# Reordering the operand splits, gates and low-rank split of a two-layer block kernel

**Profiler page.** The page is one execution under the profiler, slowest core; times in us unless marked ns, Lnnn a source line. Parts: engine busy times, 40 slices in busy tenths (PEclk is TensorE's granted clock), DMA queues, the critical chain, the costliest instruction groups (busy, mean ns, idle before and its releaser), DMA issues.

```text
span 503.9 us, 8309 instructions
## 1 busy us (share of the span) xinstructions
PE 499.1 (99%) x2981; PEld 467.7 (93%) x2981; DVE 347.9 (69%) x824; ACT 130.4 (26%) x272; POOL 142.0 (28%) x122
## 2 busy tenths in 40 slices
PE   8999999999999999999999999999999999999997
PEld 8999999999999999999999899999999999999986
DVE  3966988857766685776897975665747566574753
ACT  4732334212233122331252321210212111111200
POOL 1000010003443142431205462441516244152620
PEclk9999999999999999999999999999999999999999
DMA  8845204428476574657899752433425233340212
GB/s 317 320 144 166 91 1 148 157 89 262 163 245 195 196 231 171 197 184 268 273 410 339 298 168 87 145 102 126 130 69 161 85 129 103 134 138 19 103 47 84
DMA packets 41125, 84.34 MB, mean 167 GB/s; under 512 B 3803, under 2 KB 24667, under 8 KB 41084
## 3 DMA queue, kind: packets, MB, share of 16 engines
q1 hardware_dynamic: 31884, 61.16, 36.6%
q10 hardware_dynamic: 9200, 22.65, 12.3%
HBM read 58.82 MB, written 24.97 MB: 166 GB/s over the span
## 4 chain that ended last, share of the span: by engine, by line
PE 98%; DMA 1%; DVE 1%; issue 0%; ACT 0%; DVEq 0%
PE b_p L1265 10%; PE b_x L1283 7%; PE b_x L1286 7%; PE b_x L1285 7%; PE b_m L1231 6%; PE b_p L1266 5%; PE b_y L1285 5%; PE b_y L1286 5%; PE b_y L1283 5%; PE b_m L1241 3%; PE b_w L1283 2%; PE b_z L1285 2%; PE b_w L1285 2%; PE b_z L1286 2%; PE b_z L1283 2%; PE b_w L1286 2%
## 5 line engine op out<-in xcount | busy, mean ns | idle before, releaser
L566 ACT CAST a_hi<-mixed 128x512 fp32r<-128x512 f32 x63 | 38.1, 620 | 167.4 <-DVE mixed L870 88.3
L1265 PE MATMUL b_p<-wp,a_hi 128*128 128x464 f32 (+1 forms) x224 | 72.5, 377 | 0.0
L512 POOL TENSOR_TENSOR xs<-xs,mixw_sb 128x464 f32<-128x464 f32 (+1 forms) x28 | 36.3, 1307 | 115.2 <-DMA xs<-x_scratch 81.5
L1266 PE MATMUL b_p<-wp,a_lo 128*128 128x232 f32 (+1 forms) x224 | 60.0, 268 | 0.0
L882 DVE TENSOR_TENSOR s_lo<-mixed,s_hi 128x512 fp32r<-128x512 f32 x56 | 45.4, 834 | 20.5 <-ACT s_hi L578 20.5
L578 ACT CAST s_hi<-mixed 128x512 fp32r<-128x512 f32 x56 | 34.7, 621 | 77.3 <-POOL mixed L484 41.2
L875 DVE TENSOR_TENSOR a_lo<-mixed,a_hi 128x512 fp32r<-128x512 f32 x63 | 47.4, 779 | 9.4 <-ACT a_hi L566 8.8
L484 POOL TENSOR_TENSOR mixed<-mixed 128x512 f32<-128x512 f32 x13 | 17.6, 1353 | 120.9 <-DVE a_lo L875 120.9
L976 DVE TENSOR_TENSOR xs<-b_x,xs 128x464 f32<-128x464 f32 (+1 forms) x54 | 33.5, 620 | 22.9 <-PE b_x L1286 20.0
L1265 PEld LDWEIGHTS b_p<-wp,a_hi 128*128 128x128 f32 x224 | 42.0, 188 | 4.7
L1266 PEld LDWEIGHTS b_p<-wp,a_lo 128*128 128x128 f32 x224 | 42.7, 191 | 0.2
(11 more groups left out here) (260 smaller groups left out, 1210.0 us busy)
## 6 DMA issues: line engine op xcount, KB each, us to landing
blk<-x_scratch SPq DMA_DIRECT2D x16, 512.0 KB, 3.3
blk<-in_xblk SPq DMA_DIRECT2D x14, 516.0 KB, 3.9
xs<-in_x SPq DMA_DIRECT2D x16, 296.0 KB, 3.6
x_scratch<-xs SPq DMA_DIRECT2D x16, 296.0 KB, 4.5
w_raw<-in_wcat SPq DMA_DIRECT2D x8, 546.0 KB, 8.3
xs<-x_scratch SPq DMA_DIRECT2D x14, 280.0 KB, 3.2
out_dram<-xs SPq DMA_DIRECT2D x14, 280.0 KB, 2.5
praw<-in_wcat ACTq DMA_DIRECT2D x8, 464.0 KB, 6.1
```

The source lines that it names most:

```text
L512: pool.tensor_tensor(x_rows, x_rows, bbase[:, a:b], ALU.add).then_inc(x_biased[q], 1)
L566: act.copy(a_hi[:, op, :, :], mixed[:, op, :, :]).then_inc(ahi_done[op], 1)
L1265: pe.matmul(both, x_hi, wp[:, k, :, 0:PLAIN[l]], start=(k == 0), stop=False, skip_group_check=True)
L1266: ins = pe.matmul(dst, x_lo, wp_hi[:, k, 0:PLAIN[l]], start=False, stop=(k == NCH - 1), skip_group_check=True)
```

**Timings so far.**

| what | value |
|---|---|
| time, median of 3 runs | 506.58 us (505.61 to 508.07) |
| profiled execution: time, span | 505.61 us, 503.9 us |
| TensorE matmuls busy | 499.1 us (99%) |
| TensorE weight loads busy | 467.7 us (93%) |
| VectorE busy | 347.9 us (69%) |
| ScalarE busy | 130.4 us (26%) |
| GpSimd busy | 142.0 us (28%) |
| chain that ended last | PE 98%; DMA 1%; DVE 1% |
| granted TensorE clock | full in all slices |
| first low-rank matmul of pair 8 (L1316, b_z) in the chain | starts at 284.31 us |

**Computes.**

```python
x = x + L0_ffn(L0_cond(x, cond))   # out = h W' + b + softmax-gated choice of ranks 8,16,32,64
x = x + L1_ffn(L1_cond(x, cond))   # out = h W' + b + sum over 8 experts of sparsemax weight * (h A_e) B_e
```

**Change tried.** On ScalarE the cast of S4 goes ahead of the first gate's exponential; on VectorE the splits of S2 and S4 go ahead of the first gate. In pair 2 the `split_ut` of the first tile moves behind the splits of the sums and the first mixture sum. In pair 7 the splits of A21 and A22 go ahead of the addition from `b_x` (`fin21`). In pair 8 the casts and splits of the low-rank matrix move behind the second `split_ut`, and the load of the weight slot B22 goes ahead of two waits and the load of `lb`. No operation is added or removed.

```diff
--- before.py
+++ after.py
@@ -718,9 +718,8 @@
                 prepares = PREP_FIRST <= g <= PREP_LAST
                 if g > FULL:
                     split_s(S2, g)
+                    split_s(S4, g)
                 gate_exp(2 * g)
-                if g > FULL:
-                    split_s(S4, g)
                 if g == AGG_PAIR:
                     place_kernels(0)
                 if prepares:
@@ -732,10 +731,10 @@
                 if g == PAIRS - 1:
                     load_slot(B11, P1)
                 if g == PAIRS:
+                    load_slot(B22, P3)
                     act.wait_ge(c12_done, PAIRS)
                     act.wait_ge(c22_done, PAIRS)
                     act.dma_start(lb_raw[:, :], bcat1).then_inc(lb_loaded, 16)
-                    load_slot(B22, P3)
                     load_slot(T3, P7)
                 split_ut(2 * g)
                 if g < LAST:
@@ -745,8 +744,6 @@
                     prep_split(1, g)
                 if g == PAIRS - 1:
                     load_slot(B21, P2)
-                if g == PAIRS:
-                    split_rank()
                 if g < LAST:
                     split_a(A12, g + 1)
                 split_ut(2 * g + 1)
@@ -760,6 +757,7 @@
                     load_slot(T1, P5)
                     split_slot(B21)
                 if g == PAIRS:
+                    split_rank()
                     split_slot(B22)
                 if prepares:
                     prep_store(g)
@@ -1134,13 +1132,12 @@
                 take(b_x, 0, g, took_p1)
 
             for g in range(FULL, LAST + 1):
-                gate(2 * g)
                 if g > FULL:
                     split_s(S2, g)
                     split_s(S4, g)
+                gate(2 * g)
                 gate(2 * g + 1)
                 if g == FULL:
-                    split_ut(2 * g)
                     for i in S_ORDER:
                         split_s(i, g)
                 if g != PAIRS:
@@ -1149,13 +1146,12 @@
                     split_ut(2 * g)
                 if g < LAST:
                     sum_mix(2 * g + 2, 0)
-                if g not in (FULL, PAIRS - 1):
+                if g != PAIRS - 1:
                     split_ut(2 * g)
                 if g < LAST:
                     sum_mix(2 * g + 2, 1)
                 if g == PAIRS:
                     take_first(g)
-                    split_rank()
                 if g < LAST:
                     split_a(A11, g + 1)
                     split_a(A12, g + 1)
@@ -1192,15 +1189,13 @@
                 dve.wait_ge(c21_done, g + 1)
                 take(b_w, 2, g, took_w)
                 take_plain(1, g)
-                if g < LAST and g != PAIRS - 1:
+                if g < LAST:
                     split_a(A21, g + 1)
                     split_a(A22, g + 1)
                 dve.wait_ge(p_done[P7], made(g))
                 dve.wait_ge(took_w, made(g))
                 take(b_x, 2, g, fin21)
                 if g == PAIRS - 1:
-                    split_a(A21, g + 1)
-                    split_a(A22, g + 1)
                     split_slot(B21, 1)
                 if g < LAST:
                     split_s(S1, g + 1)
```

**After the run.** Run time went up by 0.62%.

The changed kernel took 509.27 us (median of 7 runs, 508.79 to 509.94), the kernel before 505.83 us beside it (7 runs, 505.36 to 508.07). The ratio is 1.0062, with a 95% interval of 1.0049 to 1.0076: a small loss, but clear of noise. The profiled executions have spans of 507.7 and 503.9 us, a difference of 3.8 us: that of before was one of its quicker ones.

What follows compares the result with a forecast made beforehand. The prediction took TensorE to bound the kernel, busy 499.1 of 503.9 us. Its terms, 0.9 + 0.5 + 0.5 + 0.8 = 2.7 us on 506.58, gave 509.3 us, range 507.3 to 511.2.

Steps and rivals of the forecast that it cites:

- Reordering can't gain since TensorE has hardly a gap: Whole kernel: no work is removed, so a gain could only come from gaps in TensorE, and hardly any were found.
- The way to a gain that the forecast allowed: Pairs 7 and 8: earlier GpSimd sums, less VectorE contention, only the existing stall goes; 506.2 us; chance of faster 0.04.
- Pair 2, 0.9 us: Pair 2, second turn: the split it waits for moves behind the sum ending near 97.4; cost about 0.9 us.
- Steady pairs lose nothing: Steady pairs: the gate chain starts 1 to 2 us later but had some 3 us of slack; nothing lost.
- Pair 7 loses 0.5 us at its gates: Pair 7, near the layer change: loses about 0.5 us in the same way as the gate of pair 8.
- Pair 8's gate loses 0.9 us: Pair 8: gate ends near 276.0, TensorE wants it at 275.15; 0.9 us, before about 0.4 comes back.
- The 0.4 us that was to come back: Pair 8, TensorE's next turn after the gate wait: a stall of about 0.4 us there goes.
- The low-rank split in pair 8 loses 0.8 us: Pair 8: behind two operand splits it ends near 285.6, its matmul would come at 284.8; about 0.8 us.

**Why the time came out as forecast, and which terms did not.**

**The main cause, shown.** TensorE was the bottleneck at 99% busy with nearly no gap, so a pure reordering of VectorE and ScalarE could do little but open gaps, and it did: the time rose from 505.83 to 509.27 us, and between the profiled executions by 3.8 us, in six waits, each at one place in one pair. The gaps below are read from the start of the same TensorE instruction in two traces; a turn is TensorE's transposition of a tile's gated hidden rows. The two largest parts are the gate move and the low-rank split. In pairs 7 and 8 VectorE's first gate had started while GpSimd made the last operand sum, and now it stands behind that sum (1.56 us), its cast on ScalarE (0.63) and its split (about 0.7). With the gate move alone the kernel took 507.8 us against 506.31, ratio 1.0027 (1.0016 to 1.0038); with only this move taken back from the changed kernel the ratio to the kernel before went from 1.0062 (1.0049 to 1.0076) to 1.0036 (1.0023 to 1.0049). The low-rank split, placed behind two operand splits, cost as much within the uncertainty (alone: 507.54 us, ratio 1.0025, a gap of 1.23 us); which of the two is larger is not shown. Smaller is the split of the first tile's turned hidden rows in pair 2, placed behind four sum splits (alone: a gap of 0.80 us in the trace, though its timed ratio, 1.0021, reaches no change).

**Reordering can't gain since TensorE has hardly a gap: held in the main.** There was one small one: TensorE had stalled 0.4 us at the second turn of pair 8, and that went with the change. The splits of A21 and A22 alone are enough for it: with them alone moved ahead, 0.45 us came back and about 0.2 us was lost in the one profiled run. The way to a gain that the forecast allowed, 506.2 us if GpSimd's sums started earlier and its contention with VectorE fell, came true in its first half only: the last sum for pair 8 started 0.8 us earlier against TensorE than before, but VectorE's sum splits took 1157 ns in the mean for 834.

**Pair 2, 0.9 us as the split of the turned rows comes after TensorE's second turn wants it: held,** 0.81 in the changed kernel. VectorE's order in a stretch in which it has no idle time put the new end of the split at 97.36 against the 97.4 forecast.

**Steady pairs lose nothing, since their gates have 3 us of slack: held.** TensorE's starts moved by 0.09 us from pair 2 to pair 7 and by -0.05 from pair 8 to 15. The gate of pair 10 ends 1.5 us later against TensorE and its turn still finds it done, 1.7 us before it is wanted (3.2 before the change). With the gates alone moved VectorE's sum splits were as slow as in the changed kernel (1149 ns in the mean), and again nothing slipped there: in the steady pairs VectorE's longer busy time (347.9 us became 362.9 in all) costs nothing.

**Pair 7 loses 0.5 us at its gates: too small, 1.08 measured** (0.48 and 0.60). With the gates alone moved it was 0.77 (0.18 and 0.59), after a wait of ScalarE for a store that was nearly as short as in the kernel before (9.11 us against 9.02). In the changed kernel ScalarE went on from that wait 0.3 us later against TensorE, and that is the rest. The forecast read a single execution, in which the store was done early. With a later one the old order stalls there too, by 0.43 to 0.60 us in three of the four further profiles that have it. Part of the 3.8 us between two single profiles may therefore be this stall, which the profile of the kernel before happens not to have; the medians differ by 3.4.

**Pair 8's gate loses 0.9 us: too large, 0.44 measured.** The chain of sum, cast, split and gate was right (its end, 277.99, against a mixture through at about 277.7), but TensorE itself had come later by then: the last low-rank matmuls of pair 7 had waited 0.52 us for an addition. The splits of the operands A21 and A22, moved ahead of it, push it back: with these splits alone moved the wait was 0.23 us. The rest most likely comes from a weight slot that landed late in that execution and held VectorE up for 0.60 us; this was not tested by itself. This wait was in no term of the sum. Without it and without the earlier splits (gate move alone) the gate's gap was 1.23 us. The 0.4 us that was to come back came back (0.41).

**The low-rank split in pair 8 loses 0.8 us: too small, 1.23 measured.** The place was right; the end of the split against TensorE was mis-sized. The two operand splits ahead of it took 3.36 us, where they took 2.27 before; nearly all that time they ran beside GpSimd's four additions to the rows of x, which start when the second gate is done. With the low-rank moves alone the two splits took 3.05 us and the low-rank split behind them 2.07, for the same gap.

Term by term the sum was 0.9 + 0.5 + 0.5 + 0.8, and the trace has 0.81 + 1.08 + (0.44 - 0.41) + 1.23, plus 0.52 for the missed wait, 3.7 us in all. That 509.3 met 509.27 is in part luck: two terms were too small, one too large and one missing, and the forecast added 2.7 us to 506.58, the median of three runs, where the measured rise was 3.4 us from 505.83, the median of seven that hold these three. In two further sets of runs the median of the kernel before was 506.31 and 506.33 us. The forecast gave "slower" 0.54 and "same" 0.42; the measured 0.6% is clear of noise, but it is small.

**What to carry to other kernels.**

When the bottleneck engine is full, a reordering elsewhere is judged by deadlines: write down when the full engine asks for each result, and check each moved result against it in every stretch that differs from the steady one (first pair, layer change), not only in the steady one. Do not put a short operation with a near deadline (a gate, a small split) behind one that waits for a slower engine's long chain. Compare the start of the same instruction in two traces: with an unchanged order the jumps show each gap to 0.1 us, while the timed ratios of single parts here are uncertain by 0.1 to 0.2%. But profile an unchanged stretch more than once, since the time of a transfer may make or hide a gap.

**What the runs showed of the hardware.**

A VectorE operation that reads two operands from SBUF and starts while GpSimd adds ends only with GpSimd's addition or after it. In the kernel before, in pair 7, an operation on 4 columns took 0.93 us in the first gate and 0.16 in the second; in the changed kernel, where GpSimd is through, it takes 0.16 in every gate. VectorE's and GpSimd's timelines:

```profile
242.19 0.93 DVE L921 TENSOR_TENSOR sc<-hid_sb,first_in 128x4 f32<-128x4 f32 x1
```

```profile
241.54 1.56 POOL L492 TENSOR_TENSOR mixed<-mixed 128x512 f32<-128x512 f32 x1
```

It ends at 243.12, GpSimd's addition at 243.10. So it is throughout: of VectorE's operations with both inputs in SBUF that start inside a GpSimd addition, over 0.1 us ahead of its end (47 before, 58 after the change), none ends before that addition, while of those with one input in a bank of TensorE's results 56 of 62 and 59 of 64 do. After the change the splits of S2 stand in that place, and the mean of the 56 sum splits rises from 834 to 1157 ns. The Trainium skill, page "SBUF — State Buffer", section "Who interferes with whom", states that a VectorE instruction with two SBUF inputs contends with a GpSimd instruction that reads SBUF. The traces agree, by the counts above. In the steady pairs it matters little: the operation stretched is the one in front of a wait for the same GpSimd addition, and no start of TensorE moved. In pair 8 it matters: there it stretched the two operand splits ahead of the low-rank split.

ScalarE's wait for the stores of pair 6 varied from 9.02 to 9.93 us over seven executions, and in the five with the old order of the gates a gap of up to 0.6 us went on and off with it. In these five the issuing instruction of the second store took 0.95 to 1.90 us, and the time from its end to ScalarE's next issue was always 4.5 to 4.6 us.
